# Looking up 16 of 39 embedding fields of the first tile by 0/1 matrices on TensorE instead of by indirect DMA

### What is the reference?

```python
e = jnp.stack([tbl_0[ids[:, 0]], ..., tbl_38[ids[:, 38]]], axis=1)      # (2048, 39, 16)
def _cin_layer(h, h0, W, b):
    z = jnp.einsum('bhd,bmd->bhmd', h, h0)
    z = z.reshape(z.shape[0], -1, z.shape[-1])
    return relu(jnp.einsum('oc,bcd->bod', W, z) + b[None, :, None])
y0 = _cin_layer(e, e, W0, b0)                       # 128 outputs
next_hidden, direct0 = y0[:, :64, :], y0[:, 64:, :]
direct1 = _cin_layer(next_hidden, e, W1, b1)
z = jnp.sum(jnp.concatenate([direct0, direct1], axis=1), axis=-1)
h = jnp.concatenate([z, dense_ctx], axis=1)
h = jnp.maximum(h @ W_top1 + b_top1, 0.0)
h = jnp.maximum(h @ W_top2 + b_top2, 0.0)
y = h @ W_top3
```

### What was edited?

Of the first tile, 16 fields (twelve tables of 1000 rows, four of 1250) are no longer gathered; the host puts these fields last, and permutes the weights to match. Their ids are read into all of 125 partitions, and their tables into SBUF with 8 or 10 table rows in each partition. ScalarE turns the ids into floats and copies the row numbers to PSUM; VectorE compares the two in 16 operations into 0/1 matrices of 125 x 1024 or 125 x 1280; TensorE multiplies table pieces (125 x 16) by them in 136 products of 128 columns, four fields side by side in column groups at 0, 32, 64 and 96. ScalarE stages the sums, and SyncE writes them to `x_dram` with twelve further DMAs. The other 23 fields of tile 0 are gathered, transposed, staged and written as before, now with four DMAs instead of three. Tiles 1 to 15 are as before, but for the order of the fields.

```diff
+ROWS_OF = {1000: (125, 8), 1250: (125, 10)}
+HOT_ROWS = 125
+HOT = (1000, 1000, 1000, 1250)
+SIDE = 4
+POOLED = F - SIDE * len(HOT)
+FIRST_PIECES = -(-POOLED * D // P)
+FIRST_LAST = POOLED * D - (FIRST_PIECES - 1) * P
+HOT_AGAIN = max(0, -(-(XROWS - F - POOLED) // SIDE))
...
+HOT_FIELDS = SIDE * len(HOT)
+HOT_BATCH = 2
+POOLED_AGAIN = min(XROWS - F, POOLED) * D
...
+def field_order(sizes):
+    hot = []
+    for v in HOT:
+        hot += [f for f in range(F) if sizes[f] == v and f not in hot][:SIDE]
+    return [f for f in range(F) if f not in hot] + hot
...
+        room = t_tiles[0:HOT_ROWS].rearrange("p h j c -> p (h j c)")
+        hot_tables_sb = room[:, 0:HOT_TABLES]
+        hot_ids_sb = room[:, HOT_TABLES:HOT_TABLES + HOT_FIELDS * P].bitcast(I32)
+        hot_numbers = room[:, HOT_TABLES + HOT_FIELDS * P:HOT_TABLES + 2 * HOT_FIELDS * P]
+        counts_at = HOT_TABLES + 2 * HOT_FIELDS * P
+        hot_counts_sb = room[:, counts_at:counts_at + sum(HOT_COUNTS)]
+        s_room, x_room = (tiles[0:HOT_ROWS].rearrange("p k c -> p (k c)") for tiles in (s_tiles, head_tiles))
+        unit_room = units_flat[0:HOT_ROWS, 4 * BANK:]
+        one_hot = [part[:, 0:SIDE * c * P].rearrange("p (g c b) -> p g c b", g=SIDE, b=P)
+                   for part, c in zip((s_room, x_room, unit_room, s_room), HOT_CHUNKS)]
+        hot_stage = direct0[:, 0:len(HOT) * P]
...
+        hot_count_ps = ps_1[0:HOT_ROWS, 0:sum(HOT_COUNTS)]
+        hot_ps = [ps_0[:, n * BANK:n * BANK + HOT_BATCH * P] for n in range(2)]
...
             sp.dma_start(ids_ring[:, 0, :], ids[0]).then_inc(first_ids_in, 16)
+            sp.dma_start(hot_counts_sb, hot_counts).then_inc(hot_counts_in, 16)
+            sp.dma_start(hot_ids_sb, bass.AP(hot_ids.tensor, hot_ids.offset, [[0, HOT_ROWS], [1, HOT_FIELDS * P]]))\
+                .then_inc(hot_ids_in, 16)
...
+            def hot_lines(line, count):
+                rows = x_dram[0]
+                return bass.AP(rows.tensor, rows.offset + line * P, [[P, D], [SIDE * D * P, count], [1, P]])
+            def write_hot(batch):
+                first = batch * HOT_BATCH
+                sp.wait_ge(hot_staged, batch + 1)
+                for g in range(SIDE):
+                    rows = hot_stage[g * 32:g * 32 + D].rearrange("d (m b) -> d m b", b=P)
+                    at = (POOLED + first * SIDE + g) * D
+                    sp.dma_start(hot_lines(at, HOT_BATCH), rows[:, first:first + HOT_BATCH, :])\
+                        .then_inc(hot_written, 16)
+                    again = min(HOT_BATCH, HOT_AGAIN - first)
+                    if again > 0:
+                        sp.dma_start(hot_lines(XD + at, again), rows[:, first:first + again, :])\
+                            .then_inc(hot_written, 16)
+            def write_first_x():
+                def to(line, count, lines=P):
+                    return x_dram[0, line:line + (count - 1) * P + lines].rearrange("(t p) b -> p t b", p=lines)
+                whole, whole_again = FIRST_PIECES - 1, POOLED_AGAIN // P
+                sp.wait_ge(x_staged, 1)
+                sp.dma_start(to(0, whole), x_stage[:, 0:whole, :]).then_inc(x_written, 16)
+                sp.dma_start(to(whole * P, 1, FIRST_LAST), x_stage[0:FIRST_LAST, whole:whole + 1, :])\
+                    .then_inc(x_written, 16)
+                sp.dma_start(to(XD, whole_again), x_stage[:, 0:whole_again, :]).then_inc(x_written, 16)
+                rest = POOLED_AGAIN - whole_again * P
+                sp.dma_start(to(XD + whole_again * P, 1, rest), x_stage[0:rest, whole_again:whole_again + 1, :])\
+                    .then_inc(hot_written, 16)
+                sp.wait_ge(hot_written, HOT_WRITTEN)
...
-            write_x(0)
+            for batch in range(2):
+                write_hot(batch)
+            write_first_x()
...
-                for f in range(F):
+                for f in range(F if i > 0 else POOLED):
...
+            def take_hot():
+                pe.wait_ge(hot_tables_in, 16)
+                for m, chunks in enumerate(HOT_CHUNKS):
+                    pe.wait_ge(hot_formed, SIDE * (m + 1))
+                    out = hot_ps[m // HOT_BATCH][:, m % HOT_BATCH * P:(m % HOT_BATCH + 1) * P]
+                    part = hot_tables_sb[:, HOT_TABLE_AT[m]:HOT_TABLE_AT[m] + SIDE * chunks * D]
+                    part = part.rearrange("p (g c d) -> p g c d", g=SIDE, d=D)
+                    for c in range(chunks):
+                        for g in range(SIDE):
+                            mm = nc.tensor.matmul(out[g * 32:g * 32 + D, :], part[:, g, c, :], one_hot[m][:, g, c, :],
+                                                  start=(c == 0), stop=(c == chunks - 1))
+                    mm.then_inc(hot_taken, 1)
...
+            take_hot()
             pe.wait_ge(consts_in, CONSTS_LANDED)
-            pe.wait_ge(gathered[0], 16 * F)
-            transpose_x(emb[0])
+            pe.wait_ge(gathered[0], 16 * POOLED)
+            transpose_first(emb[0])
...
+            def prepare_hot():
+                act.dma_start(hot_tables_sb, hot_tables).then_inc(hot_tables_in, 16)
+                act.wait_ge(hot_counts_in, 16)
+                nc.scalar.activation(hot_count_ps, hot_counts_sb, ACT.Copy).then_inc(hot_counts_ready, 1)
+                act.wait_ge(hot_ids_in, 16)
+                part = HOT_FIELDS * P // 2
+                for n in range(2):
+                    nc.scalar.activation(hot_numbers[:, n * part:(n + 1) * part], hot_ids_sb[:, n * part:(n + 1) * part],
+                                         ACT.Copy).then_inc(hot_numbers_ready, 1)
+            def stage_hot(batch):
+                act.wait_ge(hot_taken, HOT_BATCH * (batch + 1))
+                for g in range(SIDE):
+                    rows = slice(g * 32, g * 32 + D)
+                    last = nc.scalar.activation(hot_stage[rows, batch * HOT_BATCH * P:(batch + 1) * HOT_BATCH * P],
+                                                hot_ps[batch][rows, :], ACT.Copy)
+                last.then_inc(hot_staged, 1)
+            def stage_first():
+                whole = (FIRST_PIECES - 1) * P
+                act.wait_ge(x_transposed, 1)
+                nc.scalar.activation(x_stage[:, 0:FIRST_PIECES - 1, :].rearrange("p t b -> p (t b)"),
+                                     ps_x[:, 0:whole], ACT.Copy)
+                nc.scalar.activation(x_stage[0:FIRST_LAST, FIRST_PIECES - 1, :], ps_x[0:FIRST_LAST, whole:whole + P],
                                      ACT.Copy).then_inc(x_staged, 1)
 
...
+            prepare_hot()
+            stage_hot(0)
             act.wait_ge(consts_in, CONSTS_LANDED)
             nc.scalar.activation(w1_high[:], w1_split_in, ACT.Copy).then_inc(weights_high, 1)
-            stage_x(0)
+            stage_hot(1)
+            stage_first()
             evacuate0(0, PROLOGUE, 0, 0)
...
+            dve.wait_ge(hot_counts_ready, 1)
+            for m, chunks in enumerate(HOT_CHUNKS):
+                counts = hot_count_ps[:, HOT_COUNT_AT[chunks]:HOT_COUNT_AT[chunks] + chunks]
+                dve.wait_ge(hot_numbers_ready, m // HOT_BATCH + 1)
+                if m == 3:
+                    dve.wait_ge(hot_taken, 1)
+                for g in range(SIDE):
+                    at = (m * SIDE + g) * P
+                    number = hot_numbers[:, at:at + P].unsqueeze(1)
+                    nc.vector.tensor_tensor(one_hot[m][:, g, :, :], number.broadcast_to([HOT_ROWS, chunks, P]),
+                                            counts.unsqueeze(2).broadcast_to([HOT_ROWS, chunks, P]),
+                                            ALU.is_equal).then_inc(hot_formed, 1)
...
+    order = field_order([a[f"tbl_{f}"].shape[0] for f in range(F)])
+    hot = order[POOLED:]
+    a["L0_rec_W0"] = a["L0_rec_W0"].reshape(OUT, F, F)[:, order][:, :, order].reshape(OUT, F * F)
+    a["L0_rec_W1"] = a["L0_rec_W1"].reshape(OUT, H1, F)[:, :, order].reshape(OUT, H1 * F)
...
-        "ids": a["ids"].reshape(TILES, P, F),
+        "ids": a["ids"][:, order].reshape(TILES, P, F),
+        "hot_ids": a["ids"][0:P, hot].T.reshape(1, HOT_FIELDS * P),
+        "hot_tables": np.concatenate([a[f"tbl_{f}"].reshape(HOT_ROWS, -1) for f in hot], axis=1),
+        "hot_counts": np.concatenate([np.arange(HOT_ROWS * c, dtype=np.float32).reshape(HOT_ROWS, c)
+                                      for c in HOT_COUNTS], axis=1),
```

More of the change, by code:

```diff
@@ L64 @@
 X_WRITES = 3
+ROWS_OF = {1000: (125, 8), 1250: (125, 10)}
[6 more added lines that the diff above has]
+HOT_AGAIN = max(0, -(-(XROWS - F - POOLED) // SIDE))
+HOT_CHUNKS = [ROWS_OF[v][1] for v in HOT]
+HOT_TABLE_AT = [sum(SIDE * c * D for c in HOT_CHUNKS[:m]) for m in range(len(HOT))]
+HOT_TABLES = sum(SIDE * c * D for c in HOT_CHUNKS)
+HOT_COUNTS = sorted(set(HOT_CHUNKS))
+HOT_COUNT_AT = {c: sum(HOT_COUNTS[:n]) for n, c in enumerate(HOT_COUNTS)}
+HOT_FIELDS = SIDE * len(HOT)
+HOT_BATCH = 2
+POOLED_AGAIN = min(XROWS - F, POOLED) * D
+assert all(v == rows * c for v, (rows, c) in ROWS_OF.items()) and len(HOT) == 2 * HOT_BATCH
```

(36 more changed lines are left out.)

### What did one profiled run look like?

How to read it: one execution, slowest core, us unless ns; L and a number is a source line. 1 busy time by engine, 2 the same in 40 slices (tenths; PEclk the granted TensorE clock), 3 DMA queues, 4 the chain that set the end, 5 groups by cost and what they waited for, 6 DMA issues and landing times.

```text
span 1534.9 us, 14836 instructions
## 1 busy us (share of the span) xinstructions
PE 1445.9 (94%) x4384; PEld 818.7 (53%) x4384; DVE 1409.7 (92%) x1006; ACT 546.1 (36%) x452; POOL 1035.8 (67%) x643
## 2 busy tenths in 40 slices
PE   0189999999999999999999999999999999999999
PEld 0035555555555555555555555555555555555557
DVE  1068999999999999999999999999999999999972
ACT  0022434334333343334233343333233333343346
POOL 7788888888888886798888888885988860000000
PEclk9989999999999999999999999999999999999999
DMA  2478877777777877667768877676667776564500
GB/s 68 107 182 208 196 184 183 184 176 181 184 169 185 195 184 180 176 172 178 183 171 193 191 185 185 157 185 189 173 171 197 183 182 187 161 178 117 151 0 1
DMA packets 105999, 254.53 MB, mean 166 GB/s; under 512 B 19169, under 2 KB 47697, under 8 KB 105962
## 3 DMA queue, kind: packets, MB, share of 16 engines
q1 hardware_dynamic: 85530, 248.83, 62.6%
q0 software_dynamic: 20448, 5.45, 4.5%
HBM read 236.50 MB, written 17.70 MB: 166 GB/s over the span
## 4 chain that ended last, share of the span: by engine, by line
DVE 44%; PE 26%; issue 20%; DMA 5%; POOL 2%; DVEq 1%; SPq 1%; ACT 0%; POOLq 0%; ACTq 0%
DVE unit_ring L778 31%; PE ps L449 16%; DVE low_ring L817 11%; PE ps L459 7%; DMA s_tiles<-x_rows 3%; POOL emb L418 2%; DVE feat_a L862 2%; DMA x_tiles<-x_rows 2%; DVE direct_sums L855 1%; DMA y_rows<-hidden 1%; PE ps L557 0%; PE ps L559 0%; PE ps L558 0%; DVEq L796 0%; PE ps_x L559 0%
## 5 line engine op out<-in xcount | busy, mean ns | idle before, releaser
L418 POOL DMA_INDIRECT emb<-in_tbl,ids_ring x624 | 1026.6, 1645 | 190.1 <-issue 190.1
L449 PE MATMUL ps<-unit_ring,w_sb 128*128 128x512 f32 (+1 forms) x2176 | 986.4, 597 | 27.4 <-DVE unit_ring L778 25.2
L778 DVE TENSOR_TENSOR unit_ring<-s_tiles,t_tiles 128x1024 f32<-128x1024 f32 (+1 forms) x512 | 740.2, 1489 | 0.9 <-DMA s_tiles<-x_rows 0.2
L449 PEld LDWEIGHTS ps<-unit_ring,w_sb 128*128 128x128 f32 (+1 forms) x2176 | 411.7, 191 | 457.6 <-issue 413.2
L637 ACT ACTIVATE high_ring<-unit_ring 128x1536 fp32r<-128x1536 f32 (+1 forms) x256 | 323.8, 1271 | 554.0 <-DVE unit_ring L778 549.3
L817 DVE TENSOR_TENSOR low_ring<-unit_ring,high_ring 128x1536 fp32r<-128x1536 f32 (+1 forms) x256 | 381.4, 1490 | 6.3 <-ACT high_ring L637 6.3
L459 PE MATMUL ps<-high_ring,w_high 128*128 128x512 f32 x640 | 353.7, 553 | 3.6 <-DVE low_ring L817 3.6
L778 DVE TENSOR_TENSOR unit_ring<-x_tiles 117x1536 f32<-117x1536 f32 (+1 forms) x160 | 253.0, 1650 | 70.3 <-DMA x_tiles<-x_rows 70.3
L459 PE MATMUL ps<-low_ring,w_high 128*128 128x512 f32 x640 | 251.9, 394 | 0.0
L459 PE MATMUL ps<-high_ring,w_low 128*128 128x512 f32 x640 | 249.2, 389 | 0.0
L459 PEld LDWEIGHTS ps<-high_ring,w_high 128*128 128x128 f32 x640 | 120.6, 188 | 82.1 <-issue 57.2
(11 more groups left out here) (39 smaller groups left out, 196.8 us busy)
## 6 DMA issues: line engine op xcount, KB each, us to landing
s_tiles<-x_rows SPq DMA_DIRECT2D x160, 512.0 KB, 9.8
x_tiles<-x_rows SPq DMA_DIRECT2D x160, 468.0 KB
t_tiles<-y_rows SPq DMA_DIRECT2D x128, 512.0 KB, 8.1
emb<-in_tbl,ids_ring POOLq DMA_INDIRECT x624
x_rows<-x_stage SPq DMA_DIRECT2D x32, 256.0 KB, 2.4
y_rows<-hidden SPq DMA_DIRECT2D x32, 256.0 KB, 6.7
x_tiles<-in_wt SPq DMA_DIRECT2D x2, 512.0 KB, 7.5
x_rows<-x_stage SPq DMA_DIRECT2D x16, 56.0 KB, 2.0
```

Source lines behind the costliest of these rows:

```text
L418: nc.gpsimd.indirect_dma_start(out=emb[i % EMBS][:, f * D:(f + 1) * D], out_offset=None, in_=tables[f], in_offset=bass.IndirectOffsetOnAxi ...
L449: mm = nc.tensor.matmul(acc[:, q * BANK:(q + 1) * BANK], weights[:, order.index(pair), :], unit_ring[0:rows, slot, n * len(banks) + at, :] ...
L778: nc.vector.tensor_tensor(out[:, 0:len(unit) * len(banks), :], operand(left, [a for a, _ in unit]), operand(right, [b for _, b in unit]), ...
```

### What were the times without the change?

| | us |
|---|---|
| time, median of 3 | 1536.09 |
| profiled execution, its own time | 1536.87 |
| its span in the profile | 1534.9 |
| PE busy (matmul) | 1445.9 (94%) |
| DVE (VectorE) busy | 1409.7 (92%) |
| POOL (GpSimd) busy | 1035.8 (67%) |
| ACT (ScalarE) busy | 546.1 (36%) |

### What was predicted before the run?

GpSimd's issue of tile 0's 39 gathers, ahead of the first x_tiles load, was taken as the bound. Terms of -20, +5 and +1 us gave -14 us: 1522 us, range 1516 to 1531.

### Did it help?

About level: a run takes 0.2% less time than it did.

The kernel with the change takes 1533.61 us (median; 1531.68 to 1535.89), the kernel before 1536.12 us in the same comparison: a ratio of 0.998, with a 95% interval of 0.9972 to 0.9987. That is 2.5 us, less than a fifth of the 14 us forecast, and outside the range of 1516 to 1531 us. The profiled execution took 1533.17 us, its span (first to last instruction) is 1531.4 us.

The account below looks back on a forecast made before the run.

Parts of the forecast that it names:

- Sixteen gather issues fewer are worth 16 x 1.25 = 20 us of GpSimd: GpSimd, tile 0: 16 of 39 gather issues, one every 1.25 us, go away, removing 20 us.
- The compares slow the gathers by 5 us: GpSimd beside VectorE: about 12 gathers meet the compares and take 1.37 us each, not 0.94, adding 5 us.
- the sum: Whole kernel: -20 us of gather issues, +5 us of slower gathers, +1 us of staging and writes: -14 us, 1522 us.
- Ids and their conversion let the compares start near 11 us: Start of tile 0's new path: ids loaded and converted so VectorE's compares run from near 11 us to near 32.
- Compares 21 us, products at most 10 us after them: VectorE's sixteen compares take about 21 us; TensorE's last 40 products take 10 us one by one, less if column groups overlap.
- The extra staging and writing cost 1 us: Tile 0, before the read-back of x_tiles: the extra staging and write issues add about 1 us.
- What the load of x_tiles gains, the end gains: First load of x_tiles, issued at 59.88 us before the change: what it gains should move the kernel's end by as much.

### Why was the prediction wrong?

The removal was sized rightly and the direction was right; the time was missed because the ids of the new path arrived 16 us later than I assumed. Point by point:

- *Sixteen gather issues fewer are worth 16 x 1.25 = 20 us of GpSimd.* Right. The 23rd gather is issued at 34.24 us where the 39th had been at 51.69 us, 17.45 us earlier; the missing 2.55 us is a late start, since GpSimd's own ids landed late beside the new loads (first gather at 6.73 us instead of 3.89). With the tables' load held back the first gather is at 3.75 us.
- *The compares slow the gathers by 5 us.* Wrong, though it was a term of the sum. Beside the compares a gather took 0.94 us (the one at 34.24 us, with a compare running), the same as alone; beside the layer products of VectorE it takes 1.37 us. Which property of the compares spares the gathers (one operand in PSUM, or both repeated) was not tried. In the kernel with the change this made no difference, as the gathers were not the last to arrive. With all three loads on 128 partitions the compares started at 10.11 us, as the sum had it, and the kernel took 1517.2 us, not 1522: 5 us less, the size of this term.
- *Ids and their conversion let the compares start near 11 us.* **This is the step that failed.** They started at 27.17 us. The estimate named no row, and no row of the kernel before has a load of 125 partitions. The 1 MB of ids landed at 26.0 us because these loads of 125 partitions ran on 5 of the 16 DMA engines: ids and tables, 2.1 MB, went through the same five. The row numbers, 9 KB ahead of the ids on their queue, were held up beside the tables until 16.55 us, and no packet of the ids moved before 14.1 us. Shown by widening the three loads to 128 partitions and changing nothing else, so that three rows more were moved and not fewer bytes: ids at 8.9 us, first load at 40.3 us instead of 57.8, kernel at 1517.2 us, 0.9877 of the time before. Cutting them into 112 and 13 partitions gave ids at 13.2 us and 1522.8 us.
- *Compares 21 us, products at most 10 us after them.* The first is near, the second held as a bound: the 16 compares and the gaps between them run from 27.17 to 46.43 us, 19.3 us; the last 40 products take 4.5 us. The earlier groups of 32 take 1.9 to 3.6 us each, far less than 32 x 0.26 = 8.3 us, so products do overlap, and TensorE kept up with VectorE. That it is the four column groups that let them was not tried. The last 40 also felt the granted clock: 4.5 us at 0.50 (1.2 GHz), to which it had fallen while TensorE worked in short groups between waits, and 2.4 us at 1.00 (2.4 GHz) with the tables' load held back.
- *The extra staging and writing cost 1 us.* Low by some 0.6 us. From the end of the transposes to the first load it was 4.4 us before, and it is 6.0 us after (51.8 to 57.83).
- *What the load of x_tiles gains, the end gains.* Right, in every run:

| what was changed | ids in, us | first x_tiles load, us | span, us | span less load, us |
|---|---|---|---|---|
| kernel before | - | 59.88 | 1534.9 | 1475.0 |
| the change as made | 26.0 | 57.83 | 1531.4 | 1473.6 |
| ids and row numbers on 128 partitions | 22.6 | 53.70 | 1529.0 | 1475.3 |
| tables held back | 17.5 | 51.69 | 1524.3 | 1472.6 |
| loads cut into 112 and 13 | 13.2 | 45.12 | 1521.0 | 1475.9 |
| all three loads on 128 partitions | 8.9 | 40.28 | 1514.8 | 1474.5 |

The last column stays within 1472.6 to 1475.9 us. So the small gain of the change is the 2.05 us of the earlier load, plus what executions scatter by. TensorE's clock did not eat the gain: from 60 to 72 us it was 0.50 with the change and 1.00 before, and the last column is no larger for it.

The sum as it should have stood for the change as made: ids in at 26.0, conversion to the first compare 1.2, compares 19.3, last products 4.5, then staging, writes and their landing 6.8 = 57.8 us.

The Trainium skill, "DMA: Bandwidth & Descriptors", section "Why a DMA increments its semaphore by 16 and not by 1", states that a DMA runs on the largest number of engines up to 16 that divides the slowest dimension of both sides. For 125 that gives 5, and for 128 it gives 16. The traces agree: the tables' queue carried 5 packets beyond its 125 rows, and 16 beyond 128 rows; and with the 125-partition load of the tables under way and little else beside the gathers, the busy share of the 16 DMA engines was 0.38, 0.08 of it the gathers', which leaves 0.30, and 5 of 16 is 0.31. The same page, section "Queues, rings and completion order", states that each engine serves its queues in turns, packet by packet. The 9 KB of row numbers, in at 16.55 us beside the tables and at 2.97 us without them, agree.

### What carries over to other kernels?

Before counting on a load, factor its partition count: 125 looks like nearly all of 128, but it is 5 x 25, and ids that landed at 8.9 us with 128 partitions landed at 26.0 with 125. When a change replaces one slow producer (20 us of gather issue) by a chain of load, compare, product and staging, add up that chain from its first DMA to its last write, since the later of the two sets the start; the products ended at 50.95 us, some 14 us behind the last gather's landing, which is 34.24 us and the 2.40 us that the landing took before. A small load (row numbers, GpSimd's ids) can be held up by the packets it shares its engines with, and holds up what stands behind it on its queue, as the 9 KB of row numbers did the ids. Issuing the ids ahead of the row numbers was not tried; the 2.1 MB would still go through the same five engines.

### What did the runs show of the hardware that I had not expected?

- Loads on five engines lowered the rate of all the start-up loads together: 167 and 177 GB/s from 2 to 10 us, where the same bytes on 128 partitions ran at 336 and 375 GB/s. With only the tables on 125 partitions the DMA share from 6 to 15 us was 1.02 to 1.03, yet the rate only 208 to 218 GB/s, so the other engines' packets had become slower too: an ids packet took 0.57 us up to 8.2 us, against 0.31 us with all three loads on 128 (medians). Why is open.
- Widening only the loads of ids and row numbers brought the ids forward by 3.3 us; it takes the widening of the tables' load beside them to bring the rest, 13.7 us.
- Forming the layer products on VectorE stretches a gather's issue from 0.94 to 1.37 us; the compares do not stretch it at all.
